# An attention kernel whose query-weight by position-sum product changes its operand order and its place

**Profiler page.** How to read it: one execution, slowest core, us unless ns; L and a number is a source line. 1 busy time by engine, 2 the same in 40 slices (tenths; PEclk the granted TensorE clock), 3 DMA queues, 4 the chain that set the end, 5 groups by cost and what they waited for, 6 DMA issues and landing times.

```text
span 133.5 us, 3417 instructions
## 1 busy us (share of the span) xinstructions
PE 124.3 (93%) x1182; PEld 80.6 (60%) x1183; DVE 66.6 (50%) x259; ACT 64.5 (48%) x208; POOL 43.5 (33%) x107
## 2 busy tenths in 40 slices
PE   6899999999999889999799989999969999999992
PEld 2264765566677546666355545676545679886881
DVE  2599328647448538668717634667530233510041
ACT  2112322784585546798916963855277120324400
POOL 6313073000029039659806841837050000300000
PEclk9999999999999999999999999999999999999999
DMA  3799996000786999930000000000000000010001
GB/s 114 191 232 241 272 287 189 0 5 0 200 232 184 233 245 213 216 85 5 0 0 7 0 0 5 2 0 0 5 0 0 5 0 0 0 34 29 0 29 44
DMA packets 8063, 11.02 MB, mean 83 GB/s; under 512 B 1408, under 2 KB 6496, under 8 KB 8048
## 3 DMA queue, kind: packets, MB, share of 16 engines
q1 hardware_dynamic: 7168, 9.82, 29.5%
q0 software_dynamic: 544, 0.66, 2.1%
q10 hardware_dynamic: 336, 0.34, 0.8%
HBM read 5.06 MB, written 0.44 MB: 41 GB/s over the span
## 4 chain that ended last, share of the span: by engine, by line
PE 77%; DMA 6%; ACT 5%; DVE 4%; POOL 3%; issue 3%; ACTq 0%; DVEq 0%
PE psum L849 11%; PE psum L961 9%; PE psum L988 9%; PE psum L863 9%; PE psum L972 6%; PE psum L998 6%; PE psum L912 4%; PE psum L928 4%; DMA att<-tpos 3%; DMA early<-in_xpat 3%; PE psum L786 3%; ACT att L512 2%; PE psum L899 2%; PE psum L954 2%; POOL att L492 2%
## 5 line engine op out<-in xcount | busy, mean ns | idle before, releaser
L512 ACT ACTIVATE att<-att,nmax 128x288 f32<-128x288 f32 x36 | 18.9, 525 | 8.2 <-DVE nmax L697 8.1
L697 DVE CUSTOM_DVE_ANT_0 att<-psum,att 128x288 f32<-128x288 f32 x36 | 15.7, 446 | 5.3 <-PE psum L921 3.3
L492 POOL TENSOR_SCALAR att<-att,rsum 128x256 f32<-128x256 f32 (+1 forms) x36 | 17.2, 480 | 0.0
L489 POOL TENSOR_SCALAR textw<-att,rsum 128x32 f32<-128x32 f32 x32 | 9.3, 291 | 19.3 <-DVE rsum L635 19.2
L928 PE MATMUL psum<-idf,att 128*128 128x128 f32 x72 | 13.0, 285 | 2.5 <-POOL att L492 1.1
L477 POOL DMA_DIRECT2D att<-tpos x16 | 8.0, 509 | 21.7 <-ACT tpos L389 21.6
L928 PEld LDWEIGHTS psum<-idf,att 128*128 128x128 f32 x72 | 7.7, 141 | 9.4 <-issue 4.8
L461 POOL TENSOR_TENSOR rstd<-vareps,neghalf 128x1 f32<-128x1 f32 (+2 forms) x6 | 4.4, 726 | 26.5 <-DVE vareps L606 26.5
L988 PE MATMUL psum<-xnT,w_s 96*128 96x256 f32 (+1 forms) x48 | 12.5, 409 | 0.2 <-ACT xnT L521 0.2
L863 PE MATMUL psum<-wv_s,xnT 96*128 96x384 f32 (+2 forms) x32 | 12.5, 528 | 0.0
L961 PE MATMUL psum<-attT,v 128*32 128x288 f32 x192 | 12.5, 408 | 0.0
(11 more groups left out here) (110 smaller groups left out, 196.7 us busy)
## 6 DMA issues: line engine op xcount, KB each, us to landing
att<-tpos SPq DMA_DIRECT2D x32, 144.0 KB, 4.5
w_s<-in_w SPq DMA_DIRECT2D x2, 576.0 KB, 13.9
wv_s<-in_wv SPq DMA_DIRECT2D x1, 576.0 KB, 8.7
wo_s<-in_wout SPq DMA_DIRECT2D x1, 576.0 KB, 11.8
att<-tpos POOLq DMA_DIRECT2D x16, 36.0 KB, 3.7
attT<-in_bucket_mask SPq DMA_DIRECT2D x1, 447.5 KB, 11.0
wqT_s<-in_wqT SPq DMA_DIRECT2D x1, 386.0 KB, 9.6
wq_s<-in_wq SPq DMA_DIRECT2D x1, 384.0 KB, 10.7
```

Source lines behind the costliest of these rows:

```text
L489: nc.gpsimd.tensor_scalar(textw[:, (b * H // 4 + grp) * 2 + t, q * NT:(q + 1) * NT], e[:, NP:N], rsum[:, g:g + 1], 1.0, ALU.mult, ALU.mult ...
L492: nc.gpsimd.tensor_scalar(e, e, rsum[:, g:g + 1], 1.0, ALU.mult, ALU.mult).then_inc(weights_done, 1)
L512: nc.scalar.activation(e, e, ACT.Exp, bias=nmax[:, g:g + 1], scale=-1.0, accum_out=esum[:, g:g + 1]).then_inc(exp_done, 1)
L697: last = nc.vector.tensor_tensor_reduce(e, bank[:, 0:N], e, -1.0, BIG, ALU.add, ALU.min, nmax[:, g:g + 1])
```

**Starting point.**

- median of 3 executions: 135.97 us (135.45 to 138.26)
- profiled execution, own time / span: 135.38 us / 133.5 us
- PE busy: 124.3 us (93%)
- DVE / ACT / POOL busy: 66.6 / 64.5 / 43.5 us
- granted TensorE clock, mean: 1.000 of full speed
- share of PE in the chain that ended last: 77%

**Reference program.**

```python
pos_k = (pos @ Wpos).reshape(2 * n - 1, H, DK).transpose(1, 0, 2)
pos_logits = einsum('bhid,hjd->bhij', q + rel_pos_bias, pos_k)   # q = (x @ Wq) / sqrt(DK)
pos_logits = relative_shift(pos_logits)
```

**Modification.** The product takes `gpos` as stationary weights, padded to 32 columns for each pair, and `wqT_s` as moving data: four strips of 193 columns, one for each pair, into item `waT`. ScalarE scales them into a new tile `waT_s`; item `wa` then transposes this in two pieces, which ScalarE copies into `wv_s`. Both items move ahead, around the first `vt`; the load of `wqT_s` is issued ahead of that of `wv_s`, and two idle products are dropped.

```diff
--- before.py
+++ after.py
@@ -26,7 +26,7 @@
     place.insert(3 - c, (3, 32 * c))
     return place
 BURST = 6
-WARM = {("peak",): 12, ("posg",): 4, ("tok", 1): 4, ("xnT", 0): 2, ("vt", 0): 2, ("xnT", 1): 4, ("vt", 1): 1}
+WARM = {("peak",): 12, ("posg",): 4, ("tok", 1): 4, ("xnT", 0): 2, ("vt", 0): 1, ("xnT", 1): 3, ("vt", 1): 1}
 
 
 def attention_tiles(H):
@@ -68,14 +68,15 @@
     for n in (1, 2):
         add("tok", n, eng="V")
     add("xnT", 0, eng="A")
+    add("waT", eng="A")
     add("vt", 0, eng="A")
+    add("wa", eng="A")
     add("xnT", 1, eng="A")
     add("vt", 1, eng="A")
     add("v", 1, 0, eng="A")
     for n in (3, 4):
         add("tok", n, eng="V")
     add("xnT", 2, eng="A")
-    add("wa", eng="A")
     add("v", 2, 0, eng="A")
     for n in (1, 2):
         add("v", n, VH - 1, eng="V")
@@ -180,7 +181,7 @@
     tiles = attention_tiles(H)
     PER = len(tiles)
     G = B * PER
-    assert NP == 2 * TP and NT == 32 and U * H == 128 and STRIP * H == 32 and SPLIT * NB <= NS and H % 4 == 0 and B == 2
+    assert NP == 2 * TP and NT == 32 and U * H == 128 and STRIP * H == 32 and SPLIT * NB <= NS and PAIRS == 4 and H % 4 == 0 and B == 2
 
     items = plan_items(B, H, PAIRS, CHUNKS, HID, VH, LAG)
     index = {(kind, *key): i for i, (kind, key, _) in enumerate(items)}
@@ -220,7 +221,8 @@
         posw = sb("posw", [F, HDK + NB])
         mask = sb("mask", [KA, REL + TREL], BF16)
         own = sb("own", [KA, U])
-        gpos = sb("gpos", [128, PAIRS, 2 * NB])
+        gpos = sb("gpos", [128, PAIRS, 32])
+        waT_s = sb("waT_s", [128, D + 1])
         h = sb("h", [TP, NTILES, D])
         xn = sb("xn", [TP, NTILES, D])
         upper = sb("upper", [B * NT, D])
@@ -411,8 +413,8 @@
             sp.dma_start(xf[:, 0, :], xpat[:, 0, :]).then_inc(ld["x0"], 16)
             sp.dma_start(wf, wpat).then_inc(ld["w"], 16)
             sp.dma_start(posw[:], wpos).then_inc(ld["pos"], 16)
+            sp.dma_start(wqT_s[:], wqT).then_inc(ld["wqT"], 16)
             sp.dma_start(wv_s[0:KP, :, 0:HDV], wv).then_inc(ld["wv"], 16)
-            sp.dma_start(wqT_s[:], wqT).then_inc(ld["wqT"], 16)
             sp.dma_start(wq_s[:], wq).then_inc(ld["wq"], 16)
             sp.dma_start(colv[:], cols).then_inc(ld["cols"], 16)
             sp.dma_start(wk_s[:], wk).then_inc(ld["wk"], 16)
@@ -536,9 +538,15 @@
                     last = nc.scalar.copy(gpos[64:128, :, NB:2 * NB], g2[64:128])
                 elif kind == "wa":
 
-                    src = bank[:, 0:KT * H * NB].rearrange("p (k f) -> p k f", k=KT)
-                    nc.scalar.activation(wv_s[0:KP, :, HDV:], src[0:KP], ACT.Copy, scale=DK ** -0.5)
-                    last = nc.scalar.copy(wv_s[BIAS:BIAS + 1, 0, HDV:], src[BIAS:BIAS + 1, 0, :])
+                    src = bank[:, 0:KT * 128].rearrange("p (k a f) -> p k a f", k=KT, a=PAIRS)[:, :, :, 0:2 * NB]
+                    for k, rows in enumerate((KP + 1, KP)):
+                        last = nc.scalar.copy(wv_s[0:rows, k, HDV:].rearrange("p (a f) -> p a f", a=PAIRS),
+                                              src[0:rows, k])
+                elif kind == "waT":
+
+                    nc.scalar.activation(waT_s[:, 0:KP], bank[:, 0:KP], ACT.Copy, scale=DK ** -0.5)
+                    nc.scalar.copy(waT_s[:, KP:KP + 1], bank[:, KP:KP + 1])
+                    last = nc.scalar.activation(waT_s[:, KP + 1:], bank[:, KP + 1:D + 1], ACT.Copy, scale=DK ** -0.5)
                 elif kind == "k":
                     b, p = key
                     cs = slice(b * N, b * N + N)
@@ -807,14 +815,17 @@
                                                    peaks[:, n:n + 1].broadcast_to([KP, TP]), idf[0:KP, 0:KP])
                 elif kind == "wa":
 
+                    wait_emptied(pe, "waT")
+                    for k, dims in enumerate((slice(0, KP + 1), slice(KP + 1, D + 1))):
+                        last = nc.tensor.transpose(bank[0:dims.stop - dims.start, k * 128:(k + 1) * 128],
+                                                   waT_s[:, dims], idf[:])
+                elif kind == "waT":
+
                     pe.wait_ge(ld["wqT"], 16)
                     wait_emptied(pe, "posg")
-                    for k in range(KT):
-                        first, rows = (0, KP + 1) if k == 0 else (KP + 1, KP)
-                        for p in range(PAIRS):
-                            c0 = (k * PAIRS + p) * 2 * NB
-                            last = nc.tensor.matmul(bank[0:rows, c0:c0 + 2 * NB], wqT_s[:, p, first:first + rows],
-                                                    gpos[:, p, :], start=True, stop=True)
+                    for p in range(PAIRS):
+                        last = nc.tensor.matmul(bank[p * 32:(p + 1) * 32, 0:D + 1], gpos[:, p, :], wqT_s[:, p, :],
+                                                start=True, stop=True)
                 elif kind == "ta":
 
                     wait_emptied(pe, "xnT", 0)
```

**Forecast.** TensorE was taken to bound the kernel; items from 12.4 us summed to 17.6 us, and the open eviction put the second value product at about 18.0 us, 0.7 us later. Forecast 136.5 us, range 135.2 to 137.6.

**Effect.** Slower: a run takes 2.4% more time than it did.

The changed kernel took 139.32 us (median of 4, 138.73 to 142.20). The ratio to the kernel before is 1.0236, with a 95% interval of 1.0175 to 1.0297: slower by about 3.2 us, and outside the predicted range. The kernel before measured 137.12 us in the same set (135.45 to 139.28). All ratios here leave out executions that took over 1.5% longer than the fastest of the same kernel.

What follows compares the result with a forecast made beforehand.

Steps and rivals of the forecast that it cites:

- second value product: TensorE's product for tile 2, first half; started at 17.30 us before, forecast at about 18.0 us, 0.7 us later.
- four warming products: Idle TensorE products between the two new transposes and the transposes of tile 1; 1.1 us in the forecast sum.
- the main risk above: A fall of the granted clock while TensorE waits for wv_s, on the slow side; slower by over 2% had chance 0.06.
- the first text values 1.5 us late: First text-value item on TensorE, forecast to start at about 12.4 us, when wv_s lands, instead of 10.91 us.
- The landing of the value weights: Load of wv_s, now queued behind wqT_s: forecast to land at about 12.4 us.
- the old product: TensorE product right before the second value product; the change was to take out its 1.30 us.
- the eviction that it hid: Eviction of tile 2's transposes, forecast to stand open for 0.37 us before the second value product.
- gain and price: Gain: 1.30 us taken out; price: swapped loads delaying the first text values 1.5 us; said to nearly cancel.
- The rivals: Later theories of the loss: new items and uncovered eviction, or late wv_s whatever the clock does; no chances given.

**Why the prediction was wrong.**

**The main cause.** Issuing the load of the query weights ahead of that of the value weights made the value weights land at about 12.5 us instead of 10.9 us. TensorE, which bounds this stage, stood still for 1.41 us, and its granted clock then was at half, 0.50, from 13 to 16 us. The stretch from the first products of the text tokens with the value weights (the text values) to the end of the next transposes took 3.75 us (12.57 to 16.32). The same code, in an execution in which the clock stayed at 1.00, took 2.11 us for it (12.29 to 14.40): 1.64 us for the clock alone. With 0.28 us for the later landing of the value weights (12.52 against 12.24 us) this is the 1.92 us between the starts of the second value product (tile 2, first half) in the two executions, 19.91 and 17.99 us. Over the whole kernel their spans are 136.8 and 135.0 us, against 133.5 us before: about 1.8 us of the loss came with the fallen clock and the later landing, and about 1.5 us was there with the clock intact. The mean clock of the three executions that the ratio of 1.0236 counts was 0.987 to 0.988. So each had a fall of about this size, but only the first, at 138.73 us, has a trace that shows where.

**The step that failed.** The prediction summed the text values, the transposes and four warming products from 12.4 us on at the durations that the trace of before shows, all at full clock. It put the fall of the clock at nothing in the sum, called it "the main risk above", and gave slower by over 2% a chance of 0.06. The wait behind which the clock fell was one that it had forecast: the first text values 1.5 us late. With eight idle products in that wait the clock held in both traces taken, and the stretch took 2.04 us in place of 3.75.

**What was right.** The landing of the value weights: 12.4 us forecast, 12.52 measured. The strips (the products with the query weights as moving data), 0.4 forecast, took 0.46 us on the chain in the kernel with the filled wait, and lay ahead of the wait; the two transposes, 0.3 forecast, took 0.39 us. With the clock at 1.00 the second value product came 0.69 us late (17.99 against 17.30 us), and 0.7 was forecast. Against the kernel before, the text values start 1.31 us later, the transposes take 0.13 us more than the warming product and the gap that they replace, the old product of 1.30 us is gone, and the eviction that it hid costs 0.54 us in the open (17.45 to 17.99). That the forecast of 17.99 us was met to the hundredth is partly luck: four warming products took 0.86 us where 1.1 was forecast, and the open eviction 0.54 us where its row alone, 0.37, was counted.

**A smaller error behind it.** The forecast let 0.7 us pass to the end and then called gain and price nearly equal. In the traced execution at full clock the delay was 1.45 us where the attention logits start (49.62 against 48.17 us) and 1.5 us at the end (span 135.0 against 133.5 us). Ahead of these logits the chain waits for the position bands, the transfers that bring the shifted position logits: 5.14 us, against 4.37 before. With eight idle products in the early wait the logits started at 49.17 us although the second value product came later, at 18.31 us. So the extra delay in that band wait is not a fixed price of the change; what sets it stays open. In two executions at full clock the changed kernel has a ratio of 1.0101 (1.0036 to 1.0165).

**The rivals.** With the new items, but with the loads in their old order and the items moved behind both landings, the ratio was 1.0023 (0.9944 to 1.0102). So the swapped operands are not the loss; in that trace they did not gain either, since 6.33 us passed from the first text values to the second value product, against 6.32 us before. With only the two loads swapped in the kernel before, the old product ended 3.35 us late, the clock fallen again. With the two loads swapped and the wait filled with nine idle products, the ratio was 1.0153 (1.0083 to 1.0222). So the load order costs about 1% to 1.5% with the clock intact, by two executions of each kernel, and the fall of the clock adds 1.6 us where it comes.

**The two levels of the clock, and the order of the loads.** In stretches of 0.2 us the clock of the changed kernel is 1.00 up to 12.6 us, 0.50 from 12.8 to 16.0 us and 1.00 again from 16.2 us; means such as 0.83 and 0.96 belong to stretches in which it changed. The Trainium skill, "TensorE: Matmul & The Clock Gate", Part 1: The HAM clock gate, lists two states of this gate, 1.2 and 2.4 GHz, set by how busy the array has been. The traces agree on the two levels. The two loads landed in the order of their issue: 10.3 us for the query weights issued first, 12.5 us for the value weights behind them. The Trainium skill, "DMA: Bandwidth & Descriptors", Queues, rings and completion order, says that each DMA engine takes descriptors in ring order, and that completion need not follow the order of issue. For these two loads the traces agree with the first, and the second did not occur between them.

**What stays open.** Why the clock fell after a wait of 1.41 us, and after one of 1.63 us with the loads alone swapped, and not after one of 1.13 us in the changed kernel's code, was not isolated: the length, the moment and the execution differ together. Of the four executions with the loads alone swapped, one kept a mean clock of 1.000 and took 136.89 us.

**What to carry to other kernels.**

A product moved into idle time also moves its operand's load, and on one queue the loads behind it land later: price the load that is pushed back, by its bytes and by who waits for it. A wait such as the 1.41 us here, on a TensorE that bounds the stage, is to be priced twice: once at full clock and once with the work behind it at half speed (1.64 us more here). Taking out an item can also uncover an eviction that ran behind it (0.54 us here).

**What the runs showed of the hardware.**

The same code kept its clock at 1.00 after a wait of 1.13 us in one execution and went to 0.50 after one of 1.41 us in another, so one execution does not tell the price of such a wait. Four strips of 128x32 weights over 193 columns (8 matmuls of 339 ns in the median) took 0.46 us on the chain in the kernel with the filled wait, while the old order, 16 matmuls of only 18 columns, took 1.30 us. The weight loads of the old order kept their row busy for 1.47 us, those of the strips for 0.16 us. First the kernel before, then the changed one:

```profile
15.73 1.47 PEld L816 LDWEIGHTS psum<-gpos,wqT_s 128*97 128x97 f32 x16
```

```profile
10.29 0.16 PEld L827 LDWEIGHTS psum<-wqT_s,gpos 128*32 128x32 f32 x8 [0.15 <-DMA wqT_s<-in_wqT]
```

The old order streamed 288 columns in all and the strips 1544, so the columns did not set the time of the old order; that its weight loads did is read from these rows, and no run isolates it.
